# A Mamba-2 layer on one core: the last head group of each sequence issues its sums, roundings and SiLU in another order

### What is the reference?

```python
zxbcdt = hidden_states @ in_proj_w.T            # gate (8192), x (8192), B and C (8 x 128 each), dt (128)
xBC = silu(causal_conv4(xBC) + conv_b)
dt = softplus(dt + dt_bias); xs = x * dt; Adt = -exp(A_log) * dt
# within a chunk
L = exp(segment_sum(Adt)); Gm = C @ B.T
Y_diag = (Gm * L) @ xs                          # what the kernel calls mix, times xs
states = B.T @ (decay_states * xs)              # carried on with the chunk's decay
Y_off = (C @ carried_states) * exp(A_cumsum)
y = (Y_diag + Y_off + D * x) * silu(gate)
y = y * rsqrt(mean over the group of y*y + eps) * norm_w
return y @ out_proj_w.T                         # the out-projection
```

### What was edited?

It acts in the last group of each sequence alone. TensorE issues the sums of step s + 1 (with the product for the carried state, `ps_s`, in front of them) before the out-projection of step s, where it issued them after it. ScalarE rounds `mix_hi` of step s + 1 and `yt_hi` of step s in front of the SiLU of the gate, where they stood behind it (`mix_hi` behind the Square too). VectorE makes `mix_lo` in front of `yt_lo`, where it stood behind `yt_lo`, `acc` and `stats`. No work is added or left out.

```diff
--- before.py
+++ after.py
@@ -672,6 +672,25 @@
                     first_tile(i)
                 open_sum(0, 0)
 
+                def add_sums(g, s):
+
+                    c = s % CHUNKS
+                    if c < CHUNKS - 1:
+                        if c > 0:
+                            pe.wait_ge(yoff_done, received(b, g, s))
+                        pe.wait_ge(xd_done, carried(b, g, s))
+                        nc.tensor.matmul(ps_s[:, :], bt[:, c, :], xd[:, :],
+                                         start=True, stop=True).then_inc(ds_ready, 1)
+
+                    pe.wait_ge(mix_lo_done, done(b, g, s))
+                    pe.wait_ge(xs_lo_done, done(b, g, s))
+                    for j in range(HALF_HEADS):
+                        cols = slice(j * HEAD_DIM, (j + 1) * HEAD_DIM)
+                        for m, xx in ((mix_hi, xs_hi), (mix_hi, xs_lo), (mix_lo, xs_hi)):
+                            last = nc.tensor.matmul(ps_y[:, cols], m[:, j, :], xx[:, cols], start=False,
+                                                    stop=(m is mix_lo), skip_group_check=True)
+                    last.then_inc(ydiag_ready, 1)
+
                 def body(g, last_group):
                     steps = LAST_TILE_STEPS if last_group else TILE_STEPS
                     for s in range(STEPS):
@@ -680,21 +699,8 @@
 
                             pe.wait_ge(bg_kept, bg_no(b, g, CHUNKS - 1))
 
-                        if c < CHUNKS - 1:
-                            if c > 0:
-                                pe.wait_ge(yoff_done, received(b, g, s))
-                            pe.wait_ge(xd_done, carried(b, g, s))
-                            nc.tensor.matmul(ps_s[:, :], bt[:, c, :], xd[:, :],
-                                             start=True, stop=True).then_inc(ds_ready, 1)
-
-                        pe.wait_ge(mix_lo_done, done(b, g, s))
-                        pe.wait_ge(xs_lo_done, done(b, g, s))
-                        for j in range(HALF_HEADS):
-                            cols = slice(j * HEAD_DIM, (j + 1) * HEAD_DIM)
-                            for m, xx in ((mix_hi, xs_hi), (mix_hi, xs_lo), (mix_lo, xs_hi)):
-                                last = nc.tensor.matmul(ps_y[:, cols], m[:, j, :], xx[:, cols], start=False,
-                                                        stop=(m is mix_lo), skip_group_check=True)
-                        last.then_inc(ydiag_ready, 1)
+                        if s == 0 or not last_group:
+                            add_sums(g, s)
                         if not is_last(last_group, s):
                             if s == CHUNKS - 1:
 
@@ -734,6 +740,9 @@
                             key = ("tile", s, i)
                             project_tile(tile_no(b, g, s, i, last_group), tile_slot(b, s, i, last_group),
                                          ring_slot(b, key, last_group), lambda: ring_wait(b, g, key, last_group))
+
+                        if last_group and s < STEPS - 1:
+                            add_sums(g, s + 1)
 
                         if c == 0:
                             pe.wait_ge(wout_lo_first, half_no(b, g, h))
@@ -920,6 +929,12 @@
                     r = ring_pro(b, ("bg", c))
                     keep_bg(c, r, r % RING)
 
+                def turn_hi(g, s):
+
+                    act.wait_ge(y_turned, done(b, g, s))
+                    nc.scalar.activation(yt_hi[:, :, :].rearrange("p t i -> p (t i)"), ps_x[:, :],
+                                         ACT.Copy).then_inc(yt_hi_done, 1)
+
                 def make_decay(g, s):
 
 
@@ -968,13 +983,13 @@
                             hi_wout(half_no(b, g, h), 1)
                         if not is_last(last, s):
                             hi_xs(g, s + 1)
-
-
+                            if last:
+                                hi_mix(g, s + 1)
+                                turn_hi(g, s)
                             silu_gate(ring_no(b, g, ("gate", s), last), ring_slot(b, ("gate", s), last), (s + 1) % 2)
 
-                        act.wait_ge(y_turned, done(b, g, s))
-                        nc.scalar.activation(yt_hi[:, :, :].rearrange("p t i -> p (t i)"), ps_x[:, :],
-                                             ACT.Copy).then_inc(yt_hi_done, 1)
+                        if not last or is_last(last, s):
+                            turn_hi(g, s)
 
                         act.wait_ge(y_done, done(b, g, s))
                         act.wait_ge(sq_done, done(b, g, s, 1))
@@ -984,7 +999,7 @@
 
                         if c == CHUNKS - 2:
                             hi_load(wg_hi, load_no(b, g, 2 * h + 1), range(1))
-                        if not is_last(last, s):
+                        if not last:
                             hi_mix(g, s + 1)
                         if s >= CHUNKS and not last:
                             key = ("bg", s)
@@ -1408,6 +1423,8 @@
                         if not is_last(last, s):
                             make_mix(g, s + 1)
 
+                        if last and s < STEPS - 1:
+                            lo_mix(g, s + 1)
                         dve.wait_ge(yt_hi_done, done(b, g, s))
                         nc.vector.tensor_tensor(yt_lo[:, :, :].rearrange("p t i -> p (t i)"), ps_x[:, :],
                                                 f(yt_hi[:, :, :]).rearrange("p t i -> p (t i)"),
```

### What does the profiler show before the change?

One profiled execution on the slowest core, in us unless ns is written; L12 is line 12 of the kernel. 1 busy time (PEld: TensorE's weight loads), 2 busy tenths in 40 slices (PEclk: granted clock), 3 DMA queues, 4 the chain that ended last, 5 costly groups with the idle time before them and its releaser, 6 DMA issues.

```text
span 1869.1 us, 33020 instructions
## 1 busy us (share of the span) xinstructions
PE 1753.2 (94%) x10664; PEld 1365.3 (73%) x10792; DVE 1332.0 (71%) x1945; ACT 1433.8 (77%) x2150; POOL 1106.4 (59%) x968
## 2 busy tenths in 40 slices
PE   5899999999999999998678999999999999999976
PEld 3677777777777777776556777777777777777754
DVE  5667777777777776776667776777777777767665
ACT  3788888888888888787247888888888888888851
POOL 3466666566666666564335666666656676666541
PEclk9899999999999999999789999999999999999997
DMA  4112211212212222111221221222122221212110
GB/s 141 62 53 70 74 68 46 80 63 80 66 49 75 73 68 66 55 52 47 97 80 56 76 69 51 74 70 73 43 77 69 74 69 46 97 51 68 47 57 23
DMA packets 48827, 124.15 MB, mean 66 GB/s; under 512 B 15136, under 2 KB 15648, under 8 KB 40336
## 3 DMA queue, kind: packets, MB, share of 16 engines
q1 hardware_dynamic: 48784, 123.60, 19.7%
HBM read 120.39 MB, written 2.88 MB: 66 GB/s over the span
## 4 chain that ended last, share of the span: by engine, by line
PE 44%; issue 15%; POOL 15%; ACT 11%; DVE 10%; DMA 3%; SPq 1%; POOLq 0%; DVEq 0%; ACTq 0%
PE ring L504 10%; PE ring L506 10%; PE ring L505 10%; POOL wg_lo L1049 5%; POOL tile_lo L1041 4%; DVE conv L1228 3%; PE ps_s L687 3%; DMA load_raw<-w_out 2%; PE ps_y L695 2%; PE ps_s L649 2%; POOL xs_lo L1091 2%; POOL dx L1059 2%; ACT L830 1%; ACT wo_hi L813 1%; PE ps_x L642 1%
## 5 line engine op out<-in xcount | busy, mean ns | idle before, releaser
L1228 DVE SCALAR_TENSOR_TENSOR conv<-ring,par,conv 128x511 f32<-128x511 f32 (+2 forms) x480 | 358.0, 747 | 41.6 <-ACT conv L820 29.0
L1041 POOL TENSOR_TENSOR tile_lo<-tile_raw,tile_hi 128x512 fp32r<-128x512 f32 x162 | 206.8, 1284 | 202.0 <-ACT tile_hi L793 202.0
L1129 POOL TENSOR_TENSOR y<-y_sum,gate 128x512 f32<-128x512 f32 x128 | 165.5, 1293 | 246.7 <-DVE y_sum L1385 219.6
L504 PE MATMUL ring<-xn_hi,tile_hi 128*128 128x512 f32 x648 | 268.2, 414 | 6.7 <-DVE fin L1207 2.2
L1412 DVE TENSOR_TENSOR yt_lo<-ps_x,yt_hi 128x512 fp32r<-128x512 f32 x128 | 88.5, 691 | 239.0 <-ACT yt_hi L976 239.0
L506 PE MATMUL ring<-xn_hi,tile_lo 128*128 128x512 f32 x648 | 255.2, 394 | 0.0
L505 PE MATMUL ring<-xn_lo,tile_hi 128*128 128x512 f32 x648 | 254.9, 393 | 0.0
L504 PE MATMUL ring<-wg_hi,xn_hi 128*128 128x512 f32 x536 | 220.2, 411 | 2.0 <-POOL wg_lo L1049 2.0
L504 PE MATMUL ring<-wo_hi,yt_hi 128*128 128x512 f32 x512 | 206.6, 404 | 12.7 <-DVE yt_lo L1412 12.7
L1361 DVE TENSOR_TENSOR mix_lo<-ps_diff,mix_hi 128x1024 bf16<-128x1024 f32 x128 | 156.5, 1223 | 84.5 <-ACT mix_hi L937 84.3
L1049 POOL TENSOR_TENSOR wg_lo<-load_raw,wg_hi 128x512 fp32r<-128x512 f32 x136 | 174.6, 1308 | 62.3 <-ACT wg_hi L801 60.1
(11 more groups left out here) (180 smaller groups left out, 4488.6 us busy)
## 6 DMA issues: line engine op xcount, KB each, us to landing
tile_raw<-w_xbc SPq DMA_DIRECT2D x160, 256.0 KB, 2.6
load_raw<-w_gate SPq DMA_DIRECT2D x32, 1024.0 KB, 4.9
load_raw<-w_out SPq DMA_DIRECT2D x32, 1024.0 KB, 4.9
part<-x_in SPq DMA_DIRECT2D x2, 1024.0 KB, 6.0
rows_rhs<-cum_rows SPq DMA_DIRECT2D x128, 6.0 KB
rows_lhs<-cum_rows SPq DMA_DIRECT2D x128, 6.0 KB
load_raw<-w_base SPq DMA_DIRECT2D x2, 1024.0 KB, 4.8
x_cm<-x_in SPq DMA_DIRECT2D x2, 1024.0 KB, 5.4
```

What stands on the lines that cost most here:

```text
L504: nc.tensor.matmul(dst, lh, rh, start=(k == 0), stop=False)
L1041: nc.gpsimd.tensor_tensor(tile_lo[:, slot, :], tile_raw[:, slot, :], f(tile_hi[:, slot, :]), ALU.subtract).then_inc(tile_lo_done, 1)
L1129: nc.gpsimd.tensor_tensor(y[:, :], y_sum[:, :], gate[:, s % 2, :], ALU.mult).then_inc(y_done, 1)
L1228: ins = nc.vector.scalar_tensor_tensor(out=total[:, d:SEQ], in0=ring[:, bank, 0:SEQ - d], scalar=par[:, o + 3 - d:o + 4 - d], in1=total[:, ...
```

### What were the times without the change?

| what | value |
|---|---|
| time, median of 3 runs | 1872.88 us |
| the profiled execution: its own time, its span | 1871.17 us, 1869.1 us |
| TensorE busy (granted clock 0.977 of full) | 1753.2 us, 94% |
| ScalarE busy | 1433.8 us, 77% |
| VectorE busy | 1332.0 us, 71% |
| GpSimd busy | 1106.4 us, 59% |
| chain that ended last, by engine | PE 44%, issue 15%, POOL 15%, ACT 11%, DVE 10% |
| second sequence, last group: `y_sum` of steps 4, 5, 6, 7 starts | 1773.89, 1785.53, 1796.48, 1806.02 us |
| the same, step 5: gate product starts, y is turned from | 1786.12, 1788.93 us |
| the same: the chain reaches `rstd` of step 7, then `wg_lo` of the feed-forward part | 1811.84, 1812.38 us |

### What was predicted before the run?

The prediction took two last-group windows of about 90 us as bound by nearly full TensorE and waits alternating with ScalarE and VectorE. Losses of 1.4 and about 3 us, less 1.7, gave 5.4 us over two sequences: 1878.3 us, range 1871 to 1886.

### Did it help?

Run time went up by 1.0%.

The changed kernel takes 1890.04 us (median of 4 runs, 1889.07 to 1893.02) against 1872.28 us for the kernel before in the same session. The ratio is 1.0103, 95% interval [1.0091, 1.0115]. The forecast was 1878.3 us with a range of 1871 to 1886: the side is right, and the loss is about three times as large as forecast.

The account below looks back on a forecast made before the run.

Parts of the forecast that it names:

- the side: Whole kernel: slower than before; chances 0.60 slower by over 0.2%, 0.26 within 0.2%, 0.14 faster by over 0.2%.
- The sums come first and need `y_off`: Last group, steps 4 and 5: `y_off` waits behind `var` and the Square, now behind `yt_hi`, table load (1.28 us) and SiLU.
- Step 5 takes 12.4 us instead of 10.95: Last group, from one end of the sums to the next: the new cycle's terms give 12.4 us, 1.4 us lost.
- Steps 0 to 4 lose about 3 us: Last group: output-weight scaling and `wg_hi` rounding stand behind the later SiLU, costing about 3 us more.
- Step 6 gives back about 1.7 us: Last group: the out-projection of step 6 runs while y of step 7 is made, gaining about 1.7 us.
- The strongest way to the other side, 1867 us: Delays in steps 0 to 4 off the path, y of step 7 earlier: about 3 us gained per sequence; faster by over 0.2%: 0.14.
- The sum: End of the last group, with `rstd` and the feed-forward chain, moves by about 2.7 us; two sequences give 5.4 us.

### Why the side was right and the size wrong

**The main cause.** Once TensorE issues the sums of the next step in front of the out-projection, the out-projection (3.04 us) no longer covers the time that VectorE needs to reach `y_off`. VectorE makes `y_off` from the bank `ps_s`, and the next product into `ps_s`, which stands in front of the sums, waits until that is done. TensorE waits for `y_off`, 7.9 us in the second sequence against 0.3 us before, and behind such a wait its clock is at 1.2 GHz (granted clock 0.50 from 1810.30 to 1813.00). Two runs show that this is TensorE's order. With that order alone the kernel took 1913.01 us, against 1870.85 before; with the orders of ScalarE and VectorE alone it took 1877.49 us. And with TensorE's new order kept only where the next sums take no `y_off` the kernel took 1876.96 us, ratio 1.0022 where the whole change has 1.0103. How much is the clock shows a run in which products that nobody reads fill TensorE's idle stretches: 1881.88 us, 11.0 above the kernel before of its own session, where the whole change is 17.8 above.

**The sums come first and need `y_off`, which stands behind `var`, the Square, the SiLU and a table load of 1.28 us.** Right about the wait, which in steps 4 and 5 is the largest, though it is the product `ps_s` in front of the sums that waits, for its bank. Whether a second bank for `ps_s`, or the sums in front of that product, takes the wait away was not tried. With `y_off` moved ahead of `var`, so that it waits no more for the Square, the kernel took 1881.02 us. The Trainium skill, in "ScalarE: Activation LUTs", section "What ACT_TABLE_LOAD costs", gives about 1.28 us for the load and about as much again for a drain. The trace agrees with the load, 1.28 us at 1806.81. It shows no drain in this place: `yt_hi` ends at 1806.80 and the SiLU starts at 1808.11, so here the change of tables cost 1.3 us, and the measurement decides.

**Step 5 takes 12.4 us instead of 10.95.** Wrong in size: it took 14.89 us from one `y_sum` (VectorE's addition that follows a step's sums) to the next. What failed is that the sum took every TensorE term from rows in which TensorE had never stood idle for long, `ps_s` at 0.86 us and the sums at 0.71, and put the clock at nothing. Behind the idle stretch of 2.8 us they took 2.08 and 1.20 us. With the idle stretches filled by products that nobody reads, step 5 took 12.93 us, close to the 12.4 of the sum; so the path through the engines was sized well and the clock was left out.

The Trainium skill, in "TensorE: Matmul & The Clock Gate", section "What's actually happening", says that the array has two clocks, 1.2 GHz when it has been idle and 2.4 GHz once it has been busy. The trace agrees: the mean granted clock is 1.00 in steps 3 to 6 before and 0.84 to 0.86 in steps 3 to 5 after, where TensorE stood idle for 2.8 to 5.1 us at a time.

**Steps 0 to 4 lose about 3 us, since the scaling of the output weights and the rounding of `wg_hi` stand behind the later SiLU.** The reasons were right and the size too small. These steps lost 4.99 us from `y_sum` of step 0 to that of step 5 (62.74 less 57.75). With the idle stretches filled they took 59.73 us, 1.98 more than before, so 3.0 of the 4.99 us are the clock.

Up to `y_sum` of step 4 nothing is lost, 46.00 us for 46.11: steps 0 to 2 gain 2.0 us and step 3 loses 1.9. The rounding of `wg_hi` starts at 1769.16, 33.19 us behind `y_sum` of step 0, and started 30.59 us behind it before. So TensorE waits 2.8 us for `wg_lo` where it waited 1.0, and then makes most of the gate product of step 3 at half clock. Timeline of TensorE in the changed kernel:

```profile
1774.88 0.50 PE L504 MATMUL ring<-wg_hi,xn_hi 128*128 128x512 f32 x1 [2.83 <-POOL wg_lo L1064]
...
1775.70 0.55 PE L504 MATMUL ring<-wg_hi,xn_hi 128*128 128x512 f32 x1
1776.04 0.63 PE L505 MATMUL ring<-wg_lo,xn_hi 128*128 128x512 f32 x1
```

From 1776.04 on the starts lie 0.43 us apart, where they lay 0.23 us apart.

The loss is made in step 4, which took 16.74 us from one `y_sum` to the next for 11.64. ScalarE began to scale the output weights 4.0 us ahead of `y_sum` of step 4 before the change and 1.0 us behind it after. It then worked without a pause up to the Square that `var` and `y_off` wait for, and TensorE waited 5.1 us. The scaling of the output weights before, and then, in the changed kernel, the scaling, `yt_hi` and the Square:

```profile
1769.85 2.56 ACT L807 ACTIVATE load_raw<-load_raw,par 128x512 f32<-128x512 f32 x4
```

```profile
1782.99 2.55 ACT L816 ACTIVATE load_raw<-load_raw,par 128x512 f32<-128x512 f32 x4
...
1791.30 0.60 ACT L935 ACTIVATE yt_hi<-ps_x 128x512 fp32r<-128x512 f32 x1
...
1793.71 0.62 ACT L996 ACTIVATE y_sq<-y 128x512 f32<-128x512 f32 x1
```

**Step 6 gives back about 1.7 us, because its out-projection then runs while y of step 7 is made.** Wrong in sign, and the largest single miss. The sums of step 7 take no `y_off` and were made in time, but `y_sum` of step 7 stands behind `var` and `y_off` on VectorE, and those stand behind the Square:

```profile
1823.79 0.21 DVE L1444 TENSOR_SCALAR var<-ssq 128x1 f32<-128x1 f32 x1 [0.30 <-ACT y_sq L996]
1823.92 0.68 DVE L1451 TENSOR_TENSOR y_off<-ps_s,cum_exp 128x512 f32<-128x512 f32 x1
1824.70 0.69 DVE L1400 TENSOR_TENSOR y_sum<-ps_y,y_off 128x512 f32<-128x512 f32 x1
```

From `y_sum` of step 6 to that of step 7 it took 11.10 us for 9.54, a loss of 1.56. The clock has no part in it: with the idle stretches filled it took 11.11 us. With `y_off` ahead of `var` it took 8.59 us, a gain of 0.95: a gain of the kind that was forecast exists, about half as large, and the order within VectorE's queue hides it.

**The strongest way to the other side, 1867 us, needs the sums of step 7 free of `y_off` and the delays of steps 0 to 4 off the path.** It did not come about. The sums of step 7 do take no `y_off`, but `y_sum` does. Even with the new order kept only at sums that take no `y_off` the kernel was not faster than before (1.0022 [1.0012, 1.0032]).

**The sum.** Forecast: 1.4 and 3 less 1.7 us, that is 2.7 a sequence, 5.4 in all. Measured in the second sequence: 3.94 in step 5, 4.99 before it, 1.56 behind it, 10.5 in all. Two steps of the prediction failed: the clock, put at nothing, which is 5.0 of the 10.5 us, and the gain of 1.7 us in step 6, which came out as a loss of 1.56. The first sequence lost 8.8 us, since there the clock did not fall in step 3 (11.71 us for 13.31 in the second). Together that is 19.3 us. The group of the first sequence began 0.7 us earlier than before and the part behind the last `y_sum` is 0.9 us shorter (62.20 for 63.08), and so the profiled span grew by 17.8 us, as the time did.

### What carries over to other kernels?

An instruction that looks late on a busy engine may be what covers another engine's way to an operand; before you move work ahead of it, find the last operand or free bank that the moved work waits for and look up when it is there, not only what the move is to bring forward. Price the wait that comes about twice, once as the wait and once as the clock behind it: here the clock was some 7 to 8 of 17.8 us. Look also at the order on each engine behind the moved work: the gain of the last step was there, and an instruction in front of its use hid it. And where three engines are put in a new order together, run their orders apart: TensorE's alone cost 42 us, those of the other two 6.6, and together they cost 17.8.

### What did the runs show of the hardware that had not been expected?

TensorE's clock can fall behind idle stretches of little more than 2 us, and the length of the stretch alone does not decide it. In the changed kernel TensorE waited 2.83 us in front of the gate product of step 3 in the second sequence, and the clock fell 0.8 us into that product. In the first sequence it waited 2.82 us in the same place and the clock did not fall: the starts stayed 0.23 us apart. With `y_off` ahead of `var` it waited 2.82 us there in the first sequence, and the clock was down from the first instruction (granted clock 0.50 from 846.02 to 849.50). With the orders of ScalarE and VectorE alone it fell behind 2.10 us in the second sequence. In step 5 of the changed kernel, behind 2.83 us, the first instruction ran at half rate in both sequences, `ps_s` in 2.08 and 2.07 us for 1.13. Behind an idle stretch of 0.93 us, in the kernel with `y_off` ahead of `var`, it did not fall.

So one and the same wait cost 1.6 us more in one sequence than in the other (step 3, 13.31 and 11.71 us). Products into a bank that is overwritten next are enough to hold the clock: 41 of them in a sequence made the kernel faster, and together with the earlier `y_off` they brought it from 17.8 to 4.1 us above the kernel before.
